# Reordering ScalarE's weight conversions and PSUM reads in the prologue of a GRU and FitzHugh-Nagumo scan

## The chip, the cores and the metric

The kernel runs on the 8 cores of one Trainium2 chip. Every core has a batch of 8 of the 64 sequences and its own copy of all weights; the cores exchange nothing. The metric is the device time of one execution, which is that of the slowest core, in microseconds (us).

## The reference, cut to what matters

Two scans over 64 time steps with 512 features stand one behind the other: a GRU whose state is added to its input, and a fourth-order Runge-Kutta scan that takes the first one's result as its drive.

```
gi = x @ W_ih + b_ih                    # does not depend on the state
gh = h @ W_hh + b_hh
r = sigmoid(i_r + h_r);  z = sigmoid(i_z + h_z);  n = tanh(i_n + r * h_n)
h = (1 - z) * n + z * h
x1 = x + h                              # the drive of the second scan
dq = q - q**3 / 3 - p + drive + tanh(q) @ coupling.T + bias      # 4 times a step
dp = EPSILON * (q + ALPHA - BETA * p)
q, p = clip(rk4(q, p));  out = x1 + q
```

W_ih and W_hh are 512 x 1536, coupling is 512 x 512, all fp32.

## The kernel before, in words

Features lie on the 128 partitions, in KC = 4 tiles of 128. Every fp32 weight is scaled and split into two fp16 parts: **ScalarE** makes the high part (`high_weights`, an ACTIVATE with Copy on 128x512), then **VectorE** makes the low part from the raw weight and the high part (`low_weights`). TensorE multiplies with both.

**Prologue.** Weights arrive in pieces of 256 KB, four for each gate, in `GATE_ORDER`: input weights (ih) of gate 0 (reset) and gate 2 (candidate), state weights (hh) of gates 0 and 2, then ih and hh of gate 1 (update), and behind them the coupling matrix. All transfers are issued by SyncE in this order on one queue. TensorE's order is fixed (lines 308 to 331):

- four input items (`input_item`), each of 24 matmuls of 256 columns, into the banks x_b0, x_b1, cur00, cur01: the inputs of gates 0 and 2 for the first half of the steps;
- the state sums of gates 0 and 2 into rn_b;
- `update_rows` for gate 1: 48 matmuls of 64 columns (the first 8 steps) into cur10. It waits for the low parts of ih gate 1 (`wih_lo_done`, 12);
- the state sums of gate 1 into z_b, tile by tile behind the low parts of hh gate 1;
- `update_rows` for later steps, 48 matmuls of 192 columns, into x_b0 and x_b1 ("the later rows" below). The banks must be free (`gi_done`, 2);
- `stage(0)`, the first product of tanh(q) with the coupling matrix, which waits for all low parts of the coupling (`cpl_lo_done`, 4), and in its second half for `tl_done`, the low part of tanh(q) (line 703). With it the recurrence begins.

ScalarE also reads the input sums out of PSUM (`input_gates(n)`, lines 397 to 404, with bias; two ACTIVATEs of 128x256 for each item; `update_gates`, lines 406 to 413, four of 128x64 in the prologue) and computes the sigmoids and tanh of step 0 (`reset_gate`, `candidate`, `update_gate`). VectorE computes the gates' sums (`reset_low` and others), `keep` (zd), `new_h` (h), and in line 623, a helper, most else. GpSimd computes rhn, npre and the sum x1 of step 0. Every engine executes its own list in order; all waits are on semaphores that are written by hand. Nothing plans the order at build time.

**Recurrence.** 64 steps, each with four stages of 32 matmuls of 32 columns and the GRU's state sums between them. The first product's result is read by VectorE into `part` (line 741, recorded as line 623); the first `part` of a core is used below as the mark of where its prologue ends.

Of the kernel before, what the change touches and what calls it, by code (L numbers as in the profile page):

```python
# [48 lines left out]

def gru_fhn(nc, x, cond, w_ih, w_hh, vecs_in, coupling, out):  # L50
    _, NX, KC, CX = x.shape
    B = cond.shape[2]
    HALF_T = CX // B
# [51 lines left out]
    with ctx:  # L105
# [75 lines left out]
        def flat(t):  # L181
            return t[:, :, :].rearrange("p k b -> p (k b)")
# [7 lines left out]
        def gate_features(gate):  # L190
            return slice(gate * KC * P, (gate + 1) * KC * P)
# [194 lines left out]
        def _(act):  # L386
            def high(o, a, scale, done):
                nc.scalar.activation(o, a, ACT.Copy, scale=scale).then_inc(done, 1)
# [8 lines left out]
            def input_gates(n):  # L397

                act.wait_ge(gi_sum, 2 * n + 2)
                for j in range(2):  # L400
                    row = ITEM_ROWS[n] + j
                    last = nc.scalar.activation(gi[:, 0, row, :], item_banks[n][:, j * CX:(j + 1) * CX], ACT.Identity,
                                                bias=gi_bias[:, row:row + 1], scale=X_INV)
                last.then_inc(gi_done, 1)

            def update_gates(bank, rows, cols, sums):
                act.wait_ge(gi_sum, sums)
                width = cols.stop - cols.start
                for j, i in enumerate(rows):
                    row = ROW_Z + i  # L410
                    last = nc.scalar.activation(gi[:, 0, row, cols], bank[:, j * width:(j + 1) * width], ACT.Identity,
                                                bias=gi_bias[:, row:row + 1], scale=X_INV)
                last.then_inc(gi_done, 1)
# [8 lines left out]
            def reset_gate(g):  # L422
                act.wait_ge(r1_done, g + 1)
                nc.scalar.activation(flat(r), flat(r1), ACT.Sigmoid).then_inc(r_done, 1)

            def candidate(g):
                act.wait_ge(npre_done, g + 1)
                nc.scalar.activation(flat(n_gate), flat(npre), ACT.Tanh).then_inc(n_done, 1)

            def update_gate(g):  # L430
                act.wait_ge(z1_done, g + 1)
                nc.scalar.activation(flat(zg), flat(z1), ACT.Sigmoid).then_inc(zg_done, 1)
# [28 lines left out]
            def high_weights(of, gate):  # L461
                to, source, arrived, done = (wih[0], wih_raw, wih_in, wih_hi_done) if of == "ih" else (whh[0], whh_raw, whh_in, whh_hi_done)
                for k in range(KC):
                    act.wait_ge(arrived[gate][k], 16)
                    high(to[:, k, gate_features(gate)], source[:, k, gate_features(gate)], W_SCALE, done)

            for i, (of, gate) in enumerate(GATE_ORDER):
                high_weights(of, gate)
                if i == 2:
                    input_gates(0)  # L470
                    input_gates(1)
                elif i == 3:
                    input_gates(2)
                    input_gates(3)
                elif i == 4:
                    reset_gate(0)
            candidate(0)
            for k in range(KC):
                if k == 1:
                    update_gates(cur[1][0], range(KC), FIRST_STEPS, 2 * ITEMS)  # L480
                elif k == 3:
                    update_gate(0)
                act.wait_ge(cpl_in[k], 16)
                high(cpl[0][:, k, :], cpl_raw[:, k, :], W_SCALE, cpl_hi_done)
# [136 lines left out]
        def _(dve):  # L621
# [19 lines left out]
            def reset_low(g):  # L641

                dve.wait_ge(rn_sum, g + 1)
                stt(r0[:, :, :], columns(rn_b, 1), GRU_INV, gate_cols(ROW_R, KC, g)).then_inc(r0_done, 1)

            def reset_high(g):

                dve.wait_ge(r0_done, g + 1)
                stt(r1[:, :, :], columns(rn_b, 0), GRU_INV, r0[:, :, :]).then_inc(r1_done, 1)

            def state_side_low(g):

                stt(hn0[:, :, :], columns(rn_b, 1, KC, KC), GRU_INV, hn_bias[:, :, :]).then_inc(hn0_done, 1)

            def state_side_high(g):
                dve.wait_ge(hn0_done, g + 1)
                stt(hn1[:, :, :], columns(rn_b, 0, KC, KC), GRU_INV, hn0[:, :, :]).then_inc(hn1_done, 1)
# [111 lines left out]
            def low_weights(of, gate):  # L769
                (hi, lo), source, ready, done = (wih, wih_raw, wih_hi_done, wih_lo_done) if of == "ih" else (whh, whh_raw, whh_hi_done, whh_lo_done)  # L770
                cols = gate_features(gate)
                for k in range(KC):
                    dve.wait_ge(ready, (0, 2, 1)[gate] * KC + k + 1)
                    low(lo[:, k, cols], source[:, k, cols], W_SCALE, hi[:, k, cols], done)
# [4 lines left out]

            for i, (of, gate) in enumerate(GATE_ORDER):  # L780
                low_weights(of, gate)
                if i == 4:
                    dve.wait_ge(hn_bias_done, 1)
                    dve.wait_ge(gi_done, 2)
                    reset_low(0)
                    state_side_low(0)
                    reset_high(0)
                    state_side_high(0)
# [124 lines left out]
```

## Time and profile before

| | |
|---|---|
| median of 3 runs | 469.49 us (469.24 to 473.42) |
| profiled execution | 470.11 us |
| span of its slowest core (core 0), first to last instruction | 468.2 us |
| spans of the 8 cores | 463.3 to 468.2 us |
| mean granted TensorE clock of the cores | 0.972 to 0.991 |
| granted clock in 33 to 38 us | 0.60 or less on cores 0, 1, 5, 6; 0.96 to 1.00 on cores 2, 3, 4, 7 |
| first matmul, end of the sums of gates 0 and 2, core 0 | 14.57, 28.9 us |
| busy on core 0: PE, DVE, ACT, POOL | 413.1, 430.4, 295.7, 222.5 us |

The profiled execution's time is 1.9 us above the span of its slowest core. The chain that ended last has TensorE with 78% and VectorE with 12% of the span, nearly all of it in the recurrence. The prologue is its first ninth.

### The profile page before, as it was taken

What the parts mean: (1) busy time and instruction counts of PE and PEld (TensorE: products, weight loads), DVE (VectorE), ACT (ScalarE), POOL (GpSimd) and SP (SyncE); (2) the same over time, 40 slices, a digit from 0 to 9 for tenths busy, and PEclk for the clock granted to TensorE, in tenths of its full rate; (3) what the DMA queues carried; (4) which work ended last, traced back from release to release, by engine and by line L of the source; (5) the groups of instructions that cost most, each with busy time, mean ns of one, the idle gap of its engine ahead of it and who ended that gap; (6) DMA issues with size and microseconds to landing.
All of it is one profiled execution on the core that took longest, in us unless ns stands there. A gap on an engine that the chain in (4) does not pass through costs nothing.

```text
span 468.2 us, 37349 instructions; the slowest of 8 cores (463.3 to 468.2 us)
## 1 busy us (share of the span) xinstructions
PE 413.1 (88%) x14672; PEld 401.9 (86%) x14672; DVE 430.4 (92%) x3429; ACT 295.7 (63%) x2043; POOL 222.5 (48%) x914
## 2 busy tenths in 40 slices
PE   0779988999999999999998998889988899888894
PEld 0669888999999999999998988889988889888894
DVE  2667999999999999999999999999999999999996
ACT  3774656666666666666666666666666666666663
POOL 0002665544554455445445555455545555455553
PEclk9988799999999999999999899999999999999996
DMA  7980000000000000000000000000000000000000
GB/s 143 321 259 2 6 5 2 4 15 1 2 1 5 7 1 1 1 13 1 1 1 3 15 1 1 1 13 1 1 2 0 13 1 1 1 13 1 1 1 13
DMA packets 5839, 10.27 MB, mean 22 GB/s; under 512 B 896, under 2 KB 1920, under 8 KB 5760
## 3 DMA queue, kind: packets, MB, share of 16 engines
q1 hardware_dynamic: 5760, 9.47, 7.1%
q14 instruction: 60, 0.49, 0.4%
q8 instruction: 19, 0.31, 0.3%
HBM read 8.42 MB, written 1.05 MB: 20 GB/s over the span
## 4 chain that ended last, share of the span: by engine, by line
PE 78%; DVE 12%; ACT 3%; issue 3%; DMA 2%; SPq 1%; POOL 0%; POOLq 0%
PE cur L287 42%; PE rn_b L261 10%; PE rn_b L263 10%; PE x_b L231 6%; PE z_b L261 4%; PE z_b L263 4%; DVE part L623 3%; ACT mov L442 3%; DVE q L623 3%; DMA wih_raw<-in_w_ih 2%; DVE mov L703 2%; DVE lin L623 1%; PE cur L231 1%; DVE wih_lo L623 1%; DVE base L623 1%
## 5 line engine op out<-in xcount | busy, mean ns | idle before, releaser
L287 PE MATMUL cur<-mov,cpl_lo 128*128 128x32 f16 x4096 | 143.6, 177 | 33.0 <-ACT mov L442 33.0
L287 PEld LDWEIGHTS cur<-mov,cpl_lo 128*128 128x128 f16 x4096 | 122.6, 96 | 39.0 <-ACT mov L442 38.4
L287 PE MATMUL cur<-mov,cpl_hi 128*128 128x32 f16 x4096 | 147.0, 177 | 1.0 <-DVE mov L703 1.0
L287 PEld LDWEIGHTS cur<-mov,cpl_hi 128*128 128x128 f16 x4096 | 125.8, 96 | 1.7 <-DVE mov L703 1.4
L261 PE MATMUL rn_b<-hmov,whh_lo 128*128 128x32 f16 x2048 | 118.5, 176 | 0.0
L263 PE MATMUL rn_b<-hmov,whh_hi 128*128 128x32 f16 x2048 | 118.5, 176 | 0.0
L442 ACT ACTIVATE mov<-q 128x16 f16<-128x16 f32 x384 | 79.6, 207 | 55.1 <-DVE q L623 55.1
L261 PEld LDWEIGHTS rn_b<-hmov,whh_lo 128*128 128x128 f16 x2048 | 108.5, 96 | 0.0
L263 PEld LDWEIGHTS rn_b<-hmov,whh_hi 128*128 128x128 f16 x2048 | 108.3, 95 | 0.0
L703 DVE TENSOR_TENSOR mov<-t,mov 128x16 f16<-128x16 f32 x512 | 91.5, 179 | 5.4
L623 DVE SCALAR_TENSOR_TENSOR part<-cur,base 128x16 f32<-128x16 f32 x512 | 86.4, 174 | 10.1 <-PE cur L287 9.5
L527 POOL TENSOR_TENSOR zs<-zs,zterm 128x32 f32<-128x32 f32 x192 | 48.6, 253 | 67.0 <-ACT zterm L391 66.9
L443 ACT ACTIVATE t<-q 128x16 f32<-128x16 f32 x384 | 76.5, 199 | 0.0
L261 PE MATMUL z_b<-hmov,whh_lo 128*128 128x32 f16 x1024 | 60.1, 177 | 1.1 <-DVE whh_lo L623 0.8
L263 PE MATMUL z_b<-hmov,whh_hi 128*128 128x32 f16 x1024 | 60.0, 177 | 0.0
L623 DVE SCALAR_TENSOR_TENSOR q<-cur,part 128x16 f32<-128x16 f32 x384 | 58.8, 169 | 0.0
L442 ACT ACTIVATE mov<-qraw 128x16 f16<-128x16 f32 x128 | 26.6, 208 | 50.4 <-DVE qraw L623 50.4
L261 PEld LDWEIGHTS z_b<-hmov,whh_lo 128*128 128x128 f16 x1024 | 54.6, 96 | 1.7 <-DVE whh_lo L623 1.3
L263 PEld LDWEIGHTS z_b<-hmov,whh_hi 128*128 128x128 f16 x1024 | 54.6, 96 | 0.0
L527 POOL TENSOR_TENSOR lin<-lin,lin_term 128x32 f32<-128x32 f32 x192 | 48.2, 251 | 9.7 <-DVE hn L623 0.4
L623 DVE SCALAR_TENSOR_TENSOR v<-sq,q 128x32 f32<-128x32 f32 x256 | 51.4, 201 | 0.0
L717 DVE TENSOR_TENSOR sq<-q 128x32 f32<-128x32 f32 x256 | 50.8, 198 | 0.0
(80 smaller groups left out, 812.7 us busy)
## 6 DMA issues: line engine op xcount, KB each, us to landing
wih_raw<-in_w_ih SPq DMA_DIRECT2D x12, 256.0 KB, 8.7
whh_raw<-in_w_hh SPq DMA_DIRECT2D x12, 256.0 KB, 9.4
xr<-in_x SPq DMA_DIRECT2D x2, 512.0 KB, 9.9
cpl_raw<-in_coupling SPq DMA_DIRECT2D x4, 256.0 KB, 11.5
out<-y SPq DMA_DIRECT2D x8, 128.0 KB, 2.1
vecs<-in_vecs SPq DMA_DIRECT2D x1, 14.0 KB, 2.0
h<-in_cond SPq DMA_DIRECT2D x1, 16.0 KB, 7.4
```

Of the source, the lines that this page charges most:

```text
L231: last = nc.tensor.matmul(out_cols, wp, xp, start=start and k == e == 0, stop=False, skip_group_check=True)
L261: nc.tensor.matmul(slot[:, WITH_LOW_WEIGHTS], whh[1][:, k, m * P:(m + 1) * P], hmov[:, k, WITH_LOW_WEIGHTS], start=first and i == k == 0, ...
L263: last = nc.tensor.matmul(slot[:, WITH_HIGH_WEIGHTS], whh[0][:, k, m * P:(m + 1) * P], hmov[:, k, WITH_HIGH_WEIGHTS], start=False, stop=Fa ...
L287: return nc.tensor.matmul(slot[:, cols], wp[:, k, m * P:(m + 1) * P], t[:, k, cols], start=start, stop=False, skip_group_check=True)
L442: nc.scalar.activation(mov[n % 2][:, k0:k1, HI], src[:, k0:k1, :], ACT.Tanh).then_inc(th_done, 1)
L443: nc.scalar.activation(t32[:, k0:k1, :], src[:, k0:k1, :], ACT.Tanh).then_inc(t32_done, 1)
L527: return nc.gpsimd.tensor_tensor(flat(o), flat(a), flat(b), op)
L623: return nc.vector.scalar_tensor_tensor(out=o, in0=a, scalar=k, in1=b, op0=op0, op1=op1)
L703: nc.vector.tensor_tensor(mov[n % 2][:, k0:k1, LO], t32[:, k0:k1, :], mov[n % 2][:, k0:k1, HI], ALU.subtract).then_inc(tl_done, 1)
L717: nc.vector.tensor_tensor(flat(sq), flat(q[s]), flat(q[s]), ALU.mult).then_inc(sq_done, 1)
```

## The change

ScalarE's list in the prologue is put into another order, and one group of VectorE's moves with it. No instruction is added or taken away, and the lists of TensorE, GpSimd and SyncE stay as they are.

- The four conversions of hh gate 2 now stand ahead of `input_gates(0)` and `input_gates(1)`.
- The conversions of ih gate 1 and hh gate 1 now stand ahead of `input_gates(2)` and `input_gates(3)`.
- `reset_gate(0)` moves from behind ih gate 1 to behind the first coupling conversion, `candidate(0)` behind the second.
- On VectorE the four sums for `reset_gate` move from behind ih gate 1 to behind hh gate 1.

```
--- before.py
+++ after.py
@@ ScalarE @@
             for i, (of, gate) in enumerate(GATE_ORDER):
                 high_weights(of, gate)
-                if i == 2:
+                if i == 3:
                     input_gates(0)
                     input_gates(1)
-                elif i == 3:
-                    input_gates(2)
-                    input_gates(3)
-                elif i == 4:
-                    reset_gate(0)
-            candidate(0)
+            input_gates(2)
+            input_gates(3)
             for k in range(KC):
                 if k == 1:
+                    reset_gate(0)
+                elif k == 2:
+                    candidate(0)
                     update_gates(cur[1][0], range(KC), FIRST_STEPS, 2 * ITEMS)
                 elif k == 3:
                     update_gate(0)
@@ VectorE @@
             for i, (of, gate) in enumerate(GATE_ORDER):
                 low_weights(of, gate)
-                if i == 4:
+                if i == 5:
                     dve.wait_ge(hn_bias_done, 1)
                     dve.wait_ge(gi_done, 2)
                     reset_low(0)
```

ScalarE's list in the program before, from the conversions of hh gate 0 to the first one of the coupling (an arrow points from the operands to the tile written; x4 is four instructions):

```order
 L388 ACTIVATE whh_hi<-whh_raw 128x512 x4
 L402 ACTIVATE gi<-x_b,gi_bias 128x256 x4
 L388 ACTIVATE whh_hi<-whh_raw 128x512 x4
 L402 ACTIVATE gi<-cur,gi_bias 128x256 x4
 L388 ACTIVATE wih_hi<-wih_raw 128x512 x4
 L424 ACTIVATE r<-r 128x32
 L388 ACTIVATE whh_hi<-whh_raw 128x512 x4
 L428 ACTIVATE n_gate<-npre 128x32
 L388 ACTIVATE cpl_hi<-cpl_raw 128x512
```

The same place in the changed program, from hh gates 0 and 2 to the last conversion of the coupling:

```order
 L388 ACTIVATE whh_hi<-whh_raw 128x512 x8
 L402 ACTIVATE gi<-x_b,gi_bias 128x256 x4
 L388 ACTIVATE wih_hi<-wih_raw 128x512 x4
 L388 ACTIVATE whh_hi<-whh_raw 128x512 x4
 L402 ACTIVATE gi<-cur,gi_bias 128x256 x4
 L388 ACTIVATE cpl_hi<-cpl_raw 128x512
 L424 ACTIVATE r<-r 128x32
 L428 ACTIVATE n_gate<-npre 128x32
 L411 ACTIVATE gi<-cur,gi_bias 128x64 x4
 L432 ACTIVATE zg<-z 128x32
```

(One cpl_hi row stands between r and n_gate, one between gi and zg, and one behind zg; they read like the row shown.) The reads of the cur banks moved from ahead of the eight conversions of gate 1 to behind them.

VectorE's list as a difference, from the low parts of gates 0 and 2 to the sums of the update gate:

```order
 L623 SCALAR_TENSOR_TENSOR wih_lo<-wih_raw,wih_hi 128x512 x4
-L623 SCALAR_TENSOR_TENSOR r<-rn_b,gi 128x32
-L623 SCALAR_TENSOR_TENSOR hn<-rn_b,hn_bias 128x32
-L623 SCALAR_TENSOR_TENSOR r<-rn_b,r 128x32
-L623 SCALAR_TENSOR_TENSOR hn<-rn_b,hn 128x32
 L623 SCALAR_TENSOR_TENSOR whh_lo<-whh_raw,whh_hi 128x512 x4
+L623 SCALAR_TENSOR_TENSOR r<-rn_b,gi 128x32
+L623 SCALAR_TENSOR_TENSOR hn<-rn_b,hn_bias 128x32
+L623 SCALAR_TENSOR_TENSOR r<-rn_b,r 128x32
+L623 SCALAR_TENSOR_TENSOR hn<-rn_b,hn 128x32
 L623 SCALAR_TENSOR_TENSOR cpl_lo<-cpl_raw,cpl_hi 128x512
 L623 SCALAR_TENSOR_TENSOR z<-z_b,gi 128x32
```

The four small sums of the reset gate now stand behind the low parts of hh gate 1.

## Rows read from the trace of the kernel before

**Rows 1.** Spans of cores, and their mean granted TensorE clock.

```profile
core 0: 468.2 us, clock 0.972
...
core 3: 465.5 us, clock 0.986
```

**Rows 2.** Chain that ended last, core 0, 27 to 42 us: start, length, what.

```profile
27.38 0.84 ACT gi L402 x2
...
28.77 1.62 DVE wih_lo L623 x3
...
32.41 2.60 DVE whh_lo L623 x4
...
35.45 5.96 PE x_b L231 x48
```

**Rows 3.** Waits of core 0, 0 to 62 us: total, times, longest.

```profile
PE cur L231 <- DVE wih_lo L623: 2.4, 1, 2.4
```

**Rows 4.** ScalarE's instructions in order of time, core 0: start, length, what.

```profile
22.14 0.84 ACT L402 ACTIVATE gi<-x_b,gi_bias 128x256 f32<-128x256 f32 x2 [1.18 <-PE x_b L231]
22.87 2.18 ACT L388 ACTIVATE whh_hi<-whh_raw 128x512 f16<-128x512 f32 x4
...
31.63 0.23 ACT L424 ACTIVATE r<-r 128x32 f32<-128x32 f32 x1 [1.34 <-DVE r L623]
...
34.48 0.90 ACT L411 ACTIVATE gi<-cur,gi_bias 128x64 f32<-128x64 f32 x4
35.27 1.15 ACT L388 ACTIVATE cpl_hi<-cpl_raw 128x512 f16<-128x512 f32 x2
```

**Rows 5.** GpSimd in order of time, core 0: the candidate's input.

```profile
32.34 0.25 POOL L575 TENSOR_TENSOR npre<-rhn,gi 128x32 f32<-128x32 f32 x1
```

**Rows 6.** Transfers of whh_raw, core 0: issues (durations in ns, first to last start), landing.

```profile
L215 SPq DMA_DIRECT2D whh_raw<-in_w_hh x12: 445/590/710, 8.7 to 18.2; - x12
...
DMA to landing us min/median/max: 8.2/9.4/11.3
```

**Rows 7.** VectorE in order of time, core 0.

```profile
35.78 0.19 DVE L623 SCALAR_TENSOR_TENSOR z<-z_b,z 128x32 f32<-128x32 f32 x1
35.94 1.29 DVE L623 SCALAR_TENSOR_TENSOR cpl_lo<-cpl_raw,cpl_hi 128x512 f16<-128x512 f32 x2
37.15 0.18 DVE L670 TENSOR_TENSOR zd<-zg,hmn 128x32 f32<-128x32 f32 x1
...
39.00 0.17 DVE L703 TENSOR_TENSOR mov<-t,mov 128x16 f16<-128x16 f32 x1
...
42.11 0.31 DVE L623 SCALAR_TENSOR_TENSOR part<-cur,base 128x16 f32<-128x16 f32 x2 [2.46 <-PE cur L287]
...
49.41 0.22 DVE L703 TENSOR_TENSOR mov<-t,mov 128x16 f16<-128x16 f32 x1
...
50.09 0.32 DVE L623 SCALAR_TENSOR_TENSOR part<-cur,base 128x16 f32<-128x16 f32 x2
```

**Rows 8.** Length, busy (PE, PEld, DVE, ACT, POOL), PEclk, DMA share, GB/s: core 0, core 3.

```profile
32.60:39.40 6.80, 5.95 (x69) 5.25 (x66) 6.45 (x20) 5.68 (x23) 1.10 (x3) 0.50 0.07 26
...
32.60:39.40 6.80, 5.75 (x97) 5.33 (x94) 6.49 (x19) 5.68 (x22) 1.08 (x4) 1.00 0.07 25
```

**Rows 9.** Two later-row matmuls, core 0; first later-row matmul and first `part`, core 3.

```profile
38.60 0.37 PE L231 MATMUL x_b<-xhi,wih_hi 128*128 128x192 f16 x1
38.76 0.37 PE L231 MATMUL x_b<-xlo,wih_hi 128*128 128x192 f16 x1
...
35.42 0.24 PE L231 MATMUL x_b<-xhi,wih_hi 128*128 128x192 f16 x1
...
40.24 0.30 DVE L623 SCALAR_TENSOR_TENSOR part<-cur,base 128x16 f32<-128x16 f32 x2 [0.44 <-PE cur L287]
```

**Rows 10.** Two stretches of 7.03 us in the recurrence, core 0, columns as in Rows 8.

```profile
56.16:63.19 7.03, 6.19 (x223) 5.93 (x221) 6.88 (x54) 3.95 (x31) 4.61 (x18) 0.76 0.01 3
63.19:70.22 7.03, 6.19 (x230) 5.91 (x228) 6.95 (x54) 4.16 (x33) 4.75 (x18) 1.00 0.02 6
```

## The prediction

> **What bounds the kernel now.** I read the spans of the cores first [rows 1]: they lie 2.7 us apart at two granted clocks, so what matters is the slowest core, core 0. The chain of waits came next. In the recurrence, from 42 us on, it runs through TensorE and VectorE in a pattern that the change doesn't touch. In the prologue it passes the place of the change [rows 2]: ScalarE reads the last two rows of the cur banks (27.38), only then converts ih gate 1, VectorE follows with its low parts, and TensorE waits 2.4 us for them [rows 3]. Then hh gate 1 takes its turn behind ih gate 1 in the same way (low parts 32.41 to 35.01), and the 48 later rows take 5.96 us to 41.41 [rows 2]. Stage 0 stands behind them, and VectorE can read its result into the first `part` at 42.11, after 2.46 us of idling [rows 7]. So TensorE's list bounds the prologue here, and a TensorE that is late because ScalarE did reads between conversions.
>
> From that `part` to the end is 468.2 - 42.11 = 426.1 us on core 0, and 465.5 - 40.24 = 425.3 us on core 3 [rows 1, 7, 9]: the rest is alike, so the prologue's end sets most of the difference between cores.
>
> The clock was the third view. In 32.6 to 39.4 us core 0 was granted 0.50 (the 1.2 GHz level) and core 3, with the same lists, 1.00 (2.4 GHz) [rows 8]. Before it fell TensorE had idled for 2.4 us [rows 3]. At the low level two 192-column matmuls start 0.16 us apart; on core 3 all 48, stage 0 behind them included, took 40.24 - 35.42 = 4.82 us [rows 9].
>
> **The change, part by part.** No instruction is added, so what is to be found is when each chain ends under the new order.
>
> *Conversions of gate 1.* They now wait only for their data. The last piece of hh gate 1 is issued at 18.2 and lands at most 11.3 us later, 29.5 us [rows 6]. It is ScalarE's to convert at once, if ScalarE isn't late. It isn't: hh gate 2 ends at about 23.5 (its pieces arrive one gate ahead of ih gate 1's), four reads at (22.87 - 22.14) / 2 = 0.365 us each end at about 25.0, and four conversions at (2.18 - 0.63) / 3 = 0.52 us each bring it to 27.1 [rows 4], where the first piece of hh gate 1 has just come. For hh gate 2 and the pieces before the last I have no landing of their own; I space them by 256 KB at some 320 GB/s, 0.8 us, back from 29.5. An error there is hidden unless it is over 1 us.
>
> *TensorE.* The sums of gates 0 and 2 end at 28.9 as before (their low parts are made earlier than before). The low parts of ih gate 1 end at about 28.2, so the 2.4 us of waiting go. The 48 short rows take 1.4 us to 30.3, the low part of the last hh piece is ready at 29.5 + 0.63 + 0.1 + 0.69 = 30.9, its tile of sums ends at 31.2, and the later rows start at 31.2 instead of 35.45. At full clock they and stage 0 take 4.82 us [rows 9]: TensorE would allow a `part` at 36.0.
>
> *ScalarE and VectorE to the first part.* This is what is late next. Behind the last hh conversion (next slot at 29.5 + 0.52 = 30.05) stand:
> - the four reads of cur, now paid here: 4 x 0.365 = 1.46, to 31.5;
> - the first coupling conversion, 0.52, to 32.0, then the reset gate, whose sums VectorE has ended at 31.3;
> - the candidate waits for GpSimd's npre, 0.96 us from the reset gate's start (31.63 to 32.59 in [rows 4, 5]); with the wake-up it starts at 33.05. The second coupling conversion lies inside this wait and leaves about 0.4 us of it idle;
> - four reads of 64 columns, started 0.12 later, ended 0.90 after that [rows 4], at 34.07;
> - VectorE's two sums of the update gate, 0.19 each with their gaps, and the next low part starts at 34.5. In the trace zd starts 1.21 us after that (35.94 to 37.15) [rows 7]: 35.7, instead of 37.15;
> - from zd on all is as before: the second low part of tanh starts 39.00 - 37.15 = 1.85 later, and in step 1, where nothing else is in the way, `part` starts 50.09 - 49.41 = 0.68 after that [rows 7]. So `part` starts at 38.25.
>
> The coupling's transfers are hidden: from 32.6 the DMA share is 0.07 [rows 8], and the last coupling conversion comes at 34.7. The last low part of the coupling ends about 1.05 us behind zd, at 36.8, ahead of the low parts of tanh (37.75), so it isn't the bound either. GpSimd's sum x1 lies inside the 1.85.
>
> *The sum.* 36.0 by TensorE, 38.25 by ScalarE and VectorE: the later decides. 42.11 - 38.25 = 3.9 us less; I take 3.8, a tenth off for the wake-ups at two new waits (candidate, update gate). The ends: if the last piece lands after the median 9.4 us [rows 6], at 27.6, ScalarE's own list ends its conversions at 29.2 instead of 30.05, and the gain is 4.7; if the reads cost their full 0.42 us each without overlap (0.2 us more) and the waits 0.2 each more, it is 3.2.
>
> A row and a rule differ a little on the reads. Eight reads with a bias stand in the new chain; [rows 4] give 0.365 and 0.20 us (0.79 / 4) a piece. The Trainium skill, "ScalarE: Activation LUTs", section "What ACT_TABLE_LOAD costs", puts such an ACTIVATE with a bias operand at about 280 ns + 0.833 ns a column with 93 ns of overlap, an estimate of 0.40 and 0.24 us. By it the sum would be 0.3 us later. The rows of this kernel go first.
>
> In the profiled execution that makes 470.11 - 3.8 = 466.3. The median of the runs is 0.6 us below the profiled one, so **465.7 us** is my number, -0.8%. Core 3 gains less: the `part` at 40.24 was already at full clock, its own ScalarE chain ends near 38.6, and 38.6 + 425.3 = 463.9 stays below core 0's 464.4.
>
> **The rivals.**
>
> *The clock falls all the same* (0.14). Four of the eight cores kept the full clock through the same 2.4 us gap and four lost it, so it isn't a matter of this gap alone. At the low level the later rows take 48 x 0.16 = 7.7 us, 31.2 to 38.9, and with stage 0 (0.9) `part` comes at 39.8: a gain of 2.3, 467.2 us. Against it: TensorE is nearly without a gap from the first matmul at 14.57 to the end of the later rows. The Trainium skill, "TensorE: Matmul & The Clock Gate", section "What's actually happening", says that the low rate is the default, which activity releases, and that the monitor runs freely and doesn't begin anew with a kernel. By the first half no core falls in the later rows, by the second a core may still do so by chance; that four of eight fell agrees with it.
>
> *The gain is that of a core at full clock* (0.05). If the slowest core of the timed runs has the full clock in the prologue, it goes from 40.24 to 38.65, 1.6 us: 467.9. For it: core 3 lies within 3 us of core 0. Against: a slowest core at full clock would have given about 40.4 + 426.1 + 1.9 = 468.4 before, and the fastest of the runs shown is 469.24.
>
> *The recurrence gets shorter too* (0.12). Its length differs by 0.8 us between cores 0 and 3. The clock fell again on core 0 soon after the prologue: [rows 10] show a stretch with 0.76. If that drop is a consequence of the one in the later rows, both go, and the gain is 3.8 + 0.8 or more: 464.8 and below.
>
> *Slower* (0.03). TensorE now has its idle time at the very door of the recurrence: from the end of the later rows, 35.2, to the last low part of the coupling at 36.8, 1.6 us. If that makes the clock fall there and stay low, the recurrence pays. The price: two neighbouring stretches of equal length have 223 matmuls at clock 0.76 and 230 at 1.00 [rows 10], 3% or 0.2 us for 3.4 us at the low level, 0.06 us for one. The 3.8 us are eaten up after 63 us of low clock more than now, and the whole would be 1% slower after 140 us more. On core 0 (1 - 0.972) x 2 x 468.2 = 26 us are low now. I see nothing that would multiply that, as the matmuls of the recurrence hardly depend on the level.
>
> The change does do what it says, as the lists are in order and by hand.
>
> **How the numbers follow.** Forecast 0.66, the rivals 0.14, 0.05, 0.12 and 0.03. The forecast's own range is 469.49 - 4.7 and - 3.2, with 0.2 for the scatter of runs: 464.6 to 466.5. To leave out no more than 2 in 10, the range takes in the low-clock rival and most of the shorter recurrence: 464.2 to 468.0 us. Within 1% of 469.49 (464.8 to 474.2; 1% is about what a measurement of this kernel can tell from no change) lie most of the forecast and the second and third case. Faster by over 1% are the shorter recurrence and a sliver of the forecast, 0.20; slower by over 1% a part of the last, 0.02; the same 0.78.
>
> **What would show it.** Right: TensorE's wait for wih_lo behind the rn_b sums gone; the later rows start near 31.2 on core 0 at a granted clock of 1.00; TensorE then waits for cpl_lo for over 1 us; ScalarE waits for npre (about 0.4 us); zd starts near 35.7 and `part` near 38.3; the rest 425 to 426 us. Wrong: a `part` that is still released by TensorE's later rows, a zd that hasn't moved (then the reads behind the conversions cost more than the conversions gained), or a rest beyond 427 us.

## The result and the profile after

| | before | changed |
|---|---|---|
| median of 10 runs | 469.76 us (469.06 to 473.42) | 466.91 us (466.04 to 467.27) |
| profiled execution | 470.11 us | 466.04 us |
| span of its slowest core | 468.2 us (core 0) | 464.3 us (core 4) |
| first `part` of that core | 42.11 us | 39.00 us |
| from there to its end | 426.1 us | 425.3 us |

The ratio is 0.9928, with a 95% interval of 0.9908 to 0.9949: 0.7% faster, some 3.4 us of 469.76; the plain difference of the medians is 2.85 us. That is within 1%, and 0.4 to 1.0 us short of the forecast 3.8.

The spans of the cores of the changed kernel, with their mean granted TensorE clock; they stand against [rows 1]:

```profile
core 0: 463.1 us, clock 0.993
...
core 3: 463.7 us, clock 0.987
core 4: 464.3 us, clock 0.987
core 5: 462.8 us, clock 0.980
...
core 7: 462.4 us, clock 0.980
```

The spread shrank from 4.9 to 1.9 us. Another core is the slowest, and why is in the chain of waits of core 4, in 20 to 42 us (start, length, what):

```profile
17.95 12.17 DMA whh_raw<-in_w_hh
30.14 0.63 ACT whh_hi L388
30.77 1.46 ACT gi L402 x4
32.22 0.52 ACT cpl_hi L388
32.74 0.13 ACT r L424
...
33.00 0.58 POOL rhn L527
...
33.94 0.23 ACT n_gate L428
34.17 0.83 ACT gi L411 x4
35.02 0.20 DVE z L623
...
35.95 0.68 DVE cpl_lo L623
36.63 0.11 DVE zd L670
```

Where [rows 2] had TensorE's later rows as the longest piece, there is now one transfer, the last quarter of hh gate 1, and behind it ScalarE, GpSimd and VectorE in turn. TensorE isn't in it between 18 and 38 us. The core whose last hh conversion starts latest (30.14) is the slowest.

TensorE's waits on core 4, 0 to 45 us (total, times, longest); they stand against [rows 3]:

```profile
PE cur L287 <- DVE cpl_lo L623: 1.7, 1, 1.7
PE z_b L261 <- DVE whh_lo L623: 0.7, 1, 0.7
```

The 2.4 us for wih_lo are gone, and a new wait of 1.7 us for the coupling's low parts stands ahead of stage 0. VectorE at the end of the prologue, core 4, against [rows 7] (start, length, instruction, idle time before it and its cause):

```profile
35.35 1.28 DVE L623 SCALAR_TENSOR_TENSOR cpl_lo<-cpl_raw,cpl_hi 128x512 f16<-128x512 f32 x2
36.55 0.18 DVE L670 TENSOR_TENSOR zd<-zg,hmn 128x32 f32<-128x32 f32 x1
...
38.41 0.17 DVE L703 TENSOR_TENSOR mov<-t,mov 128x16 f16<-128x16 f32 x1
...
39.00 0.31 DVE L623 SCALAR_TENSOR_TENSOR part<-cur,base 128x16 f32<-128x16 f32 x2
```

The first `part` no longer waits idle for TensorE (2.46 us in [rows 7]); it comes 0.59 us behind the last low part of tanh. Three stretches of core 4 (length, busy time of PE, PEld, DVE, ACT, POOL, then granted clock, DMA share, GB/s) tell of the clock, against [rows 8]:

```profile
31.77:36.50 4.73, 4.12 (x54) 3.89 (x50) 2.29 (x7) 4.17 (x17) 1.08 (x3) 1.00 0.24 77
36.50:39.00 2.50, 1.12 (x35) 1.00 (x36) 2.19 (x13) 1.14 (x9) 0.97 (x3) 1.00 0.00 0
39.00:42.10 3.10, 3.10 (x123) 3.10 (x120) 2.28 (x20) 1.28 (x10) 1.50 (x7) 0.51 0.03 8
```

The later rows run at 1.00, the 2.4 GHz level, on all eight cores, where four had been at 0.50 before. On core 4 the clock falls only after TensorE's idling at 36 to 38 us, into the recurrence, and the rest took 425.3 us; four more cores (2, 3, 5 and 7) fell there too.

### The profile page after: what moved, and what is told of

It is laid out like the page before. It is cut to its first block, busy times and chain, and to the rows that moved or that the text cites. A ratio compares the mean times of both kernels' runs of the same rounds, so it can differ in the third digit from the quotient of the medians.

```text
span 464.3 us, 37349 instructions; the slowest of 8 cores (462.4 to 464.3 us)
## 1 busy us (share of the span) xinstructions
PE 410.1 (88%) x14672; PEld 399.3 (86%) x14672; DVE 429.8 (93%) x3429; ACT 295.8 (64%) x2043; POOL 221.5 (48%) x914
## 3 DMA queue, kind: packets, MB, share of 16 engines
HBM read 8.42 MB, written 1.05 MB: 20 GB/s over the span
## 4 chain that ended last, share of the span: by engine, by line
PE 76%; DVE 10%; ACT 4%; SPq 3%; issue 3%; DMA 3%; POOL 0%; POOLq 0%; DVEq 0%
PE cur L287 43%; PE rn_b L263 11%; PE rn_b L261 11%; PE z_b L261 5%; PE z_b L263 5%; PE x_b L231 3%; SPq L215 3%; DVE part L623 3%; ACT mov L442 3%; DMA whh_raw<-in_w_hh 3%; DVE q L623 2%; DVE lin L623 1%; DVE mov L703 1%; DVE z L623 1%; DVE base L623 0%
```

## The experiments

Two measures are used beside the ratio. One is the time from the start of the last hh gate 1 conversion on ScalarE to the first `part` on VectorE, both on the same core: it doesn't depend on when the data land. The other is the mean span of all undisturbed cores of all runs (cores with a mean granted clock of 0.96 or more over the execution; the others, where there is a profile of them, had long stretches at 0.81, see the last section). The bound of 0.96 lets through a core that is at 0.81 for only some 10 us: in the three profiles whose labels end in `_again` all eight cores were, from 22 to 25 us on until 31 to 40 us, and no core is left out there. The runs were made on three chips (second_only to after_gap, woven to stops_filled, the three `_again`), each with its own runs of the kernel before.

| kernel | median, ratio (95%) | mean span of undisturbed cores, less that of before |
|---|---|---|
| second_only | 466.56, 0.9954 (0.9937 to 0.9971) | 463.40 - 465.71 = -2.3 |
| first_only | 469.56, 1.0008 (0.9992 to 1.0023) | +0.1 |
| before_filled | 468.25, 0.9979 (0.9964 to 0.9995) | -0.5 |
| after_gap | 468.91, 0.9998 (0.9985 to 1.0012) | -1.2 |
| woven | 466.15, 0.9906 (0.9889 to 0.9924) | 461.11 - 465.17 = -4.1 |
| woven_reads | 466.81, 0.9917 (0.9897 to 0.9937) | -3.7 (6 cores only) |
| reads_doubled | 468.44, 0.9964 (0.9947 to 0.9981) | -1.2 |
| stops_filled | 470.11, 0.9993 (0.9975 to 1.0011) | -0.7 |
| changed_again | 466.20, 0.9916 (0.9903 to 0.9930) | 462.84 - 466.28 = -3.4 |
| woven_again | 464.48, 0.9885 (0.9870 to 0.9900) | 461.48 - 466.28 = -4.8 |
| woven_reads_again | 465.83, 0.9904 (0.9889 to 0.9919) | -4.0 |

### Which of the two moves brings the gain

**second_only**: the reads of x_b stay where they were.

```
             for i, (of, gate) in enumerate(GATE_ORDER):
                 high_weights(of, gate)
-                if i == 3:
+                if i == 2:
                     input_gates(0)
                     input_gates(1)
```

> Only the reads of cur are moved behind the conversions of gate 1; the reads of x_b stay ahead of the conversions of hh gate 2. Theory ORDER (the gain is that the conversions of gate 1 no longer stand behind the reads of cur, which wait for TensorE): the whole gain stays, ScalarE is only 0.1 us later at ih gate 1 and still ahead of the landing of hh gate 1, so the last hh conversion starts on landing and the first part comes 8.9 us behind it, 466.3 to 467.3 us. Theory BOTH MOVES (each move brings a share): some 1 to 1.5 us of the 3.4 are missing, 468 us.

Measured: 466.56 us. From the last conversion to the first `part` it takes 8.86 to 8.90 us on the cores that are late (29.68 to 38.58 on core 2, 29.57 to 38.43 on core 6), and undisturbed cores gain 2.3 us. The second move alone has the changed kernel's prologue, and its time lies where ORDER put it. By the ratio it doesn't: 0.9954 is a gain of 2.2 us, where 0.9928 and 0.9916 of the changed kernel are 3.4 and 3.9, each against its own chip's runs of before, and 1.2 us missing is what BOTH MOVES forecast. The two kernels were never run on one chip, so for the second move as the cause speak the prologue, which is the same, and first_only below; a share of the first move isn't excluded by the times.

**first_only**: the kernel before, with only the reads of x_b behind hh gate 2.

```
-                if i == 2:
+                if i == 3:
                     input_gates(0)
                     input_gates(1)
-                elif i == 3:
                     input_gates(2)
                     input_gates(3)
```

> Only the reads of x_b are moved behind the conversions of hh gate 2; everything else as in the kernel before. Theory ORDER: nothing is gained, since the last read of cur still waits for TensorE's sums at 27.4 and the conversions of gate 1 stand behind it: 469.8 us within 0.3%, first part of the slowest core 41 to 42.5. Theory BOTH MOVES: 468 us.

Measured: 469.56 us, a ratio of 1.0008, and a first `part` at 41.76 us on the slowest prologue. Nothing is gained by the first move by itself: the last read of cur still holds up the conversions of gate 1.

### Is it the order, or the clock?

**before_filled**: the kernel before, TensorE's gap filled.

```
+            for _ in range(80):
+                nc.tensor.matmul(z_b[:, 0:64], wih[0][:, 0, 0:P], xhi[:, 0, 0, 0:64], start=True, stop=False, skip_group_check=True)
             pe.wait_ge(wih_lo_done, 3 * KC)
             update_rows(cur[1][0], range(KC), FIRST_STEPS)
```

> The kernel before with 80 more matmuls of 64 columns (their result is overwritten, none is used) in TensorE's 2.4 us gap ahead of the short rows. The order of ScalarE is untouched. Theory CLOCK (a good part of the gain is the clock that the gap lost on half of the cores): no core falls below 1.00 in the later rows, all take 4.8 us from their start to the first part, slowest part 40.4, and the time is 1.5 to 1.8 us less, 468.1 us. Theory NO CLOCK (the clock falls for other reasons): again some cores at 0.50 in the later rows and 469.8 us.

Measured: 468.25 us, 1.0 us less than before by the ratio, 0.5 us on the mean core. Neither theory had it, though CLOCK's 468.1 us was met: the clock was kept on five cores, and on three (1, 4 and 6) it fell in the later rows although TensorE had had no gap. Those three took 6.47 us from the first later row to `part`, the others 4.82. What is left ahead of the fall are the four short stops among the state sums of gate 1, where TensorE waits for one low part of hh gate 1 after the other (core 6: 1.0 us in all); the five cores that kept the clock had them too (0.8 to 1.1 us).

**stops_filled**: those stops filled too.

```
             for k in range(KC):
+                for _ in range(11):
+                    nc.tensor.matmul(cur[1][1][:, 0:64], wih[0][:, 0, 0:P], xhi[:, 0, 0, 0:64], start=True, stop=False, skip_group_check=True)
                 pe.wait_ge(whh_lo_done, 2 * KC + k + 1)
```

> The kernel before with its 2.4 us gap filled as in before_filled, and 11 more matmuls of 64 columns (0.3 us, result overwritten, none used) ahead of each of the four waits inside the update gate's state sums. Three of eight cores had still lost the clock in the later rows with the gap filled alone. Theory STOPS (the four short stops, 1.1 us in all, among 32-column matmuls are enough to lose it): no core falls below 1.00 in the later rows, slowest part 40.5, 1.6 us less than before, 467.7 us. Theory CHANCE (the clock falls by something TensorE's idling doesn't explain): again 2 to 4 cores at 0.50 in the later rows, 468.3 us.

Measured: 470.11 us. The clock is nearly as STOPS had it, the time not. No core was at 0.50 in the later rows; six took 4.82 us to `part`, two (0 and 1) ran at 0.81 and took 5.59. These two, at 468.2 and 468.1 us, are the slowest cores, and with such cores in the runs of before as well the ratio shows nothing (0.9993). The undisturbed cores gain 0.7 us. The added matmuls cost time themselves: the later rows start 2.0 to 3.2 us behind the start of the last hh conversion, against 1.9 to 2.0 us in the kernel before, which is a part of what is missing from the 1.6 us expected.

**after_gap**: the changed kernel, the gap put back.

```
+            pe.wait_ge(gi_done, 4)
             pe.wait_ge(wih_lo_done, 3 * KC)
             update_rows(cur[1][0], range(KC), FIRST_STEPS)
```

> The changed kernel with one more wait on TensorE: the short rows also wait for the fourth read of item sums (gi_done 4, at about 31.5), which puts a gap of some 2.6 us back into TensorE at the old place. Theory CLOCK: about half of the cores fall to 0.50 during the later rows, which start at about 33.3 and take up to 6.8 us with stage 0 instead of 4.8, so the slowest first part comes at 40 to 41.5 and the time is 468.5 us, most of the gain gone. Theory ORDER ALONE: the cores keep 1.00, TensorE allows a part at 38.1 to 38.5, hidden behind ScalarE's chain, and the time stays within 0.3 us of the changed kernel's.

Measured: 468.91 us, a ratio of 0.9998. The whole gain in the kernel's time is gone; the undisturbed cores keep 1.2 us of theirs. Core 5 of its profile shows it: TensorE's waits in 20 to 40 us, and the stretches in the gap and 0.3 us behind it:

```profile
PE cur L231 <- ACT gi L403: 2.9, 1, 2.9
```

```profile
28.90:32.00 3.10, 0.48 (x17) 0.48 (x18) 2.11 (x7) 2.90 (x9) 0.00 (x0) 1.00 0.95 294
32.30:35.30 3.00, 3.00 (x66) 2.96 (x63) 0.96 (x4) 2.10 (x9) 1.02 (x3) 0.50 0.22 85
```

After a gap of 2.9 us the clock was at 0.50; that was so on five of the eight cores (gaps of 2.5 to 3.9 us; 1.1 to 2.6 on the three that kept it), here in the short rows and state sums, whose length went from 2.2 to as much as 3.4 us. TensorE then bounds `part` again (4.8 us behind the first later row on core 7, at 39.93). The profile parts the two costs: from the last conversion to `part` it takes 8.9 us in the changed kernel, 9.2 with the gap at full clock, and 10.4 to 10.5 with the gap and the clock lost. So the gap by itself costs 0.3 us here and the clock 1.2 more. The profiled execution is the fastest of the ten (467.2), so how late `part` came in the slower ones isn't shown.

Taken together, counting cores that were granted 0.50 in the 3 us ahead of the later rows or in them: with gap and stops 5 of 8 (before) and 4 of 8 (first_only), with the stops alone 3 of 8, with the gap alone 5 of 8, with neither 0 of 8 (stops_filled), and 0 of 64 in the eight profiles of the kernels that have the changed order or a later one (26 of these were at 1.00 there and 38 at 0.81). That the gap can cost the clock is shown: put back into the changed order, it took it from five of eight cores. For the stops the case is weaker. It rests on 3 of 8 against 0 of 8, one profile each on two chips, and stops remain in the changed order, up to two in place of four. On core 0 of the changed kernel they are as long in all as the four on core 6 of before_filled, and it kept 1.00, as did the seven others of that profile (waits of core 0 there; total, times, longest):

```profile
PE z_b L261 <- DVE whh_lo L623: 1.1, 2, 0.9
```

So what made those three cores fall isn't settled. What the new order takes away for certain is the gap.

### Is the new bound what the prediction says?

**reads_doubled**: the reads of cur made twice.

```
+        again = sb("again", [P, 4, CX])
...
                 for j in range(2):
                     row = ITEM_ROWS[n] + j
+                    if n >= 2:
+                        nc.scalar.activation(again[:, 2 * n - 4 + j, :], item_banks[n][:, j * CX:(j + 1) * CX], ACT.Identity,
+                                             bias=gi_bias[:, row:row + 1], scale=X_INV)
```

> The changed kernel with each of the four reads of cur made twice, the second time into a scratch tile that nothing uses. Theory CHAIN: four more reads of 0.365 us stand in the chain, the part comes 8.86 + 1.46 = 10.3 us behind the start of the last hh conversion, 468.3 us, half of the gain gone. Theory READS HIDDEN: as the changed kernel.

Measured: 468.44 us, and 10.32 us from the last conversion to `part` (29.00 to 39.32 on core 5, 29.40 to 39.72 on core 7) against 8.86. Four reads more, 1.46 us more: the reads stand in the chain at full price.

**woven_reads**: the reads of cur in ScalarE's waits for data.

```
                 for k in range(KC):
+                    if (of, gate) == ("hh", 1) and k in (1, 3):
+                        input_gates(2 if k == 1 else 3)
                     act.wait_ge(arrived[gate][k], 16)
...
-            input_gates(2)
-            input_gates(3)
```

> Only the reads of cur are moved into ScalarE's waits for data among the hh gate 1 conversions; all else as in the changed kernel. Theory CHAIN: the four reads leave the chain (1.46 us), but the reset gate then waits for VectorE's sums behind the last low part, which gives 0.5 to 0.7 us back to the cores: part 8.2 to 8.4 us behind the start of the last hh conversion plus what this starts later (0 to 0.7 us), 466.3 us, a gain of 0.5 on the changed kernel. Theory READS HIDDEN (they cost nothing where they stand): no difference to the changed kernel.

> The reads of cur among the hh gate 1 conversions once more. Theory CHAIN: the part comes 7.9 us behind the start of the last hh conversion instead of 8.9, undisturbed cores 0.5 to 1.0 us below the changed kernel's. Theory READS HIDDEN: no difference to the changed kernel.

Measured: 466.81 and 465.83 us; 7.91 us from the last conversion to `part` (29.64 to 37.55 on core 2 of the first run), 0.95 us less than the changed kernel; the first expectation had 8.2 to 8.4 and 466.3 us. On one chip its undisturbed cores are 462.84 - 462.29 = 0.55 us below the changed kernel's.

**woven**: also the small steps in another order. On ScalarE `reset_gate(0)` and `update_gates` stand ahead of the coupling, `candidate(0)` and `update_gate(0)` behind its first conversion; on VectorE the reset gate's sums stand ahead of the last low part of hh gate 1, and this is the order behind it:

```
             dve.wait_ge(gi_done, 5)
             update_low(0)
             update_high(0)
             low_coupling(0)
             dve.wait_ge(state0_done, 2)
             keep(0)
             new_h(0)
             low_coupling(1)
             low_coupling(2)
             low_coupling(3)
```

> The changed kernel, in which ScalarE's reads of cur fill its waits for data (one item behind the first, one behind the third conversion of hh gate 1), the short rows are read before the coupling's conversions, the reset gate's sums stand on VectorE ahead of the last low part of hh gate 1, and the update gate's sums, zd and h ahead of the coupling's low parts. Theory CHAIN (the changed kernel's prologue ends 8.9 us behind the start of the last hh conversion by ScalarE's and VectorE's list, while TensorE would allow it at 1.6 + 4.8 = 6.4 us): TensorE's later rows bound the part again, it comes 6.4 to 6.8 us behind that start, 2.1 to 2.4 us less than the changed kernel, 464.6 us, a ratio of 0.988 to before. Theory LANDING (the transfers of the coupling bound): the part comes no earlier than the last coupling landing plus conversion, low part and tanh work, about 1 us less than the changed kernel, 465.9 us.

> The woven order once more. Theory CHAIN (TensorE's later rows bound the first part, 6.4 to 6.8 us behind the start of the last hh conversion instead of 8.9): undisturbed cores 1.6 to 2.2 us below the changed kernel's, 4 us below the kernel before. Theory LANDING: no more than 1 us below the changed kernel.

Measured: 466.15 and 464.48 us. On the four cores of the first run at full clock `part` comes 6.6 to 6.8 us behind the last conversion, as CHAIN had it, and 4.82 to 5.11 behind the first later row: TensorE bounds it again on core 0, and on the other three VectorE's list ends 0.1 to 0.3 us later. The first run's 466.15 against 464.6 expected goes with its other four cores, at 0.81, two of which are its slowest (463.4 and 463.6 us); the undisturbed cores gain the 4 us. ScalarE on core 5 of woven_again, in order of time:

```profile
27.41 0.82 ACT L402 ACTIVATE gi<-cur,gi_bias 128x256 f32<-128x256 f32 x2
28.13 1.14 ACT L388 ACTIVATE whh_hi<-whh_raw 128x512 f16<-128x512 f32 x2
29.17 0.83 ACT L402 ACTIVATE gi<-cur,gi_bias 128x256 f32<-128x256 f32 x2
29.88 0.64 ACT L388 ACTIVATE whh_hi<-whh_raw 128x512 f16<-128x512 f32 x1
30.44 0.23 ACT L424 ACTIVATE r<-r 128x32 f32<-128x32 f32 x1
31.30 0.93 ACT L411 ACTIVATE gi<-cur,gi_bias 128x64 f32<-128x64 f32 x4 [0.63 <-PE cur L231]
```

and VectorE there, where `part` waits for TensorE again:

```profile
37.50 0.31 DVE L621 SCALAR_TENSOR_TENSOR part<-cur,base 128x16 f32<-128x16 f32 x2 [0.31 <-PE cur L287]
```

Of the 1.6 to 2.2 us expected these cores show 462.84 - 461.48 = 1.4, and `part` comes 7.0 to 8.0 us behind the last conversion instead of 6.4 to 6.8. All eight cores were at 0.81 ahead of the later rows, and four of them in these rows too (5.6 us to `part` instead of 4.8). LANDING falls: the coupling's conversions (32.10 to 34.54) didn't wait for data. The woven order beats both kernels: 464.48 us beside 466.20 of the changed kernel and 470.05 of the kernel before, all on one chip.

**changed_again**:

> The changed kernel once more, beside the two below on one chip. Averaged over all runs and all cores at an undisturbed clock (mean granted clock of the execution 0.96 or more) the span should be 2.2 to 2.4 us below that of the kernel before, as with the second move alone, while the slowest of eight cores gains 2.5 to 3.4 us.

Measured: 466.20 us, ratio 0.9916; undisturbed cores 3.4 us below before, more than the 2.2 to 2.4 expected. The mean core of before was at 466.28 on this chip, 0.6 us above the chip of second_only, and that of the changed kernel at 462.84, 0.6 us below second_only. The profile shows one thing that differs here. All eight cores of the changed kernel were at 0.81 in the dense part of the prologue (core 0 and core 4, columns as above):

```profile
25.00:31.00 6.00, 6.00 (x163) 5.73 (x161) 5.09 (x12) 5.60 (x13) 0.57 (x1) 0.81 1.01 288
25.00:31.00 6.00, 6.00 (x164) 5.80 (x163) 4.59 (x12) 5.20 (x12) 0.20 (x1) 0.81 1.00 296
```

From the last conversion to `part` it took 8.85 to 8.89 us all the same, since ScalarE and VectorE bound it. The kernel before is bound there by TensorE's later rows, which take 0.8 us more at 0.81. If it was at 0.81 there as well, 0.8 of the 1.1 us are explained; no profile of it was taken on that chip, so this isn't shown.

## Why the prediction was right, and where it wasn't

**The mechanism** was the one that took place. TensorE's wait for wih_lo is gone, the later rows start at 31.77 on the slowest core (31.2 forecast), TensorE then waits 1.7 us for the coupling (over 1), the chain passes ScalarE, GpSimd and VectorE. Doubling the reads and taking them out of it moved the end of this chain by 1.46 and 0.95 us, so it is the bound.

**The chain, term by term**, core 4: four reads 30.77 to 32.22, 1.45 (1.46 forecast); from the reset gate's start to the candidate's 32.62 to 33.94, 1.32 (1.05); the reads of 64 columns end 1.04 behind it (1.02); to the coupling's low part 0.37 (0.43); to zd 1.20 (1.21); to the low part of tanh 1.86 (1.85); to `part` 0.59 (0.68). From the last conversion 8.86 us against 8.75. The term that missed is the way from the reset gate to the candidate. GpSimd's rhn took 0.57 us where it had taken 0.25 before, beside a low part of the coupling that now runs on VectorE (last section). I had taken a duration from a place with an idle neighbour to a place with a busy one.

**The landing** was the mis-sized term. I took 29.5 us from the slowest core before, and called it the worst. It is the worst of one core. Before the change the slowest core was the one that lost the clock; now it is the one whose last piece lands last, 30.14 in the profile, 12.2 us after its issue. A maximum over eight cores has to be taken over the new bound, not carried over from the core that was slowest under the old one. This cost 0.6 us, and `part` came at 39.00 instead of 38.25.

**The rest** took back as much: 425.3 us instead of core 0's 426.1. The forecast had left core 0's rest as it was. The drop of the clock behind the prologue was still there (0.51 in 39.0 to 42.1), so the rival in which both drops go didn't come about as told; but cores with a rest of 425 us now set the end. How long the rest is goes roughly with how often the clock falls to 0.50 between the prologue and the last 20 us. In the profile of before the cores with no such fall (4 and 7) took 424.8 and 424.9 us, those with one or two 425.2 to 425.6, and core 0, with three, 426.1. In the changed kernel the cores with none (0, 1 and 6) took 424.9 to 425.3 us, core 4 has one, and cores 5 and 7, with three, took 426.2 and 425.7. One core of second_only (1) took only 425.3 with three. So a fall cost some 0.1 to 0.4 us, where [rows 10] had given 0.2. That the 0.8 us of the rest made good the 0.75 us by which `part` was late is luck: the forecast had neither.

**From the profiled execution to the median.** 466.3 was forecast for it, 466.04 came. To get to a median I took the 0.6 us by which before's profiled execution lay above its three runs, and applied it to the changed kernel. Its profiled execution turned out to be the fastest of ten, 0.9 us below their median. That step has no ground: one execution's place among its runs says nothing of another kernel's. It made an error of 1.5 us, of which 0.3 were made good by the profiled execution itself; this is the 1.2 us between 465.7 and 466.91.

**Core 3**: 38.6 and 463.9 us forecast, 38.65 and 463.7 measured. A core that had kept the clock gains 40.24 - 38.65 = 1.6 us, by the order alone. How closely it was met is in part luck, as it hangs on when that core's data land in one execution.

**The rivals.** The clock in the later rows was kept on all eight cores, so the first didn't occur. I had weighed it by the 2.4 us gap alone, and counted four cores that lost the clock; a fifth, core 4, had lost it ahead of the later rows (0.50 from 30.5 to 33). The runs show that the gap can cost the clock, and leave open what else can. Slower by way of the recurrence didn't occur: the idle time moved to the door of the recurrence and the clock fell there on five cores, at a price that stayed small (above). The two views of a read with a bias are settled by 1.45 us for four: [rows 4] were right to 0.01. The estimate worked out from the Trainium skill, "ScalarE: Activation LUTs", section "What ACT_TABLE_LOAD costs", 1.60 us for four, was 0.15 too high here.

## What to carry to other kernels

When an in-order engine both makes what others wait for and reads what others have made, put the reads where it would wait for data anyway, and not between two pieces that are ready; here the order alone brought some 1.6 us, and another 2 us on a core where waits of TensorE had been followed by the loss of the full clock. After such a move find the new bound before the size: list the chain behind the last arrival, double one of its links and take one out, and take the maximum over the cores anew. What the chain then shows can be moved again: the same reads placed in the waits, with the gates' sums ahead of the coupling's low parts, took off a further 1.7 us.

## What the runs showed of the hardware

**GpSimd is slower beside VectorE's low parts.** GpSimd and VectorE, core 4 of the changed kernel (start, length, instruction, idle time before it):

```profile
33.00 0.57 POOL L527 TENSOR_TENSOR rhn<-r,hn 128x32 f32<-128x32 f32 x1 [29.94 <-ACT r L424]
```

```profile
32.77 0.69 DVE L623 SCALAR_TENSOR_TENSOR cpl_lo<-cpl_raw,cpl_hi 128x512 f16<-128x512 f32 x1 [0.86 <-ACT cpl_hi L388]
```

The same rhn took 0.25 us before, at 32.00 on core 0, where VectorE was idle until 32.41; on all eight cores of the changed kernel it took 0.57 beside a low part, and on all eight of before 0.25 with VectorE idle. The time hangs on how much of the low part is left: rhn ends 0.1 us behind it each time, and on seven cores of woven_reads, where it started 0.39 us into the low part instead of 0.23, it took 0.40. The Trainium skill, "GPSIMD Engine Reference", section "1. Specifications", says that GpSimd shares its SBUF interfaces with VectorE and contends with instructions that have two SBUF inputs, as these low parts have; the trace agrees, with 0.3 us here.

**The clock can fall with no gap ahead of it.** In before_filled four waits of some 0.3 us among 32-column matmuls were followed by a fall to 0.50 on three of eight cores; with the stops filled on none. Two waits of the same 1.1 us in all were followed by no fall in the changed kernel, so the stops aren't shown to be the cause.

**A third reading of the granted clock.** In eight of the thirteen profiles some cores were granted neither 1.00 nor 0.50 but 0.81 for long stretches. Core 2 of woven, two of the stretches (columns as above):

```profile
60.00:80.00 20.00, 17.97 (x678) 17.49 (x675) 19.66 (x161) 12.46 (x95) 11.43 (x45) 0.81 0.01 3
80.00:100.00 20.00, 18.81 (x685) 18.34 (x681) 18.85 (x160) 12.77 (x95) 10.04 (x42) 0.81 0.04 11
```

and the spans and mean clocks of the cores of that execution:

```profile
core 0: 461.5 us, clock 0.983
core 1: 461.0 us, clock 0.986
core 2: 463.4 us, clock 0.926
core 3: 462.0 us, clock 0.926
core 4: 460.7 us, clock 0.984
core 5: 461.7 us, clock 0.987
core 6: 463.6 us, clock 0.926
core 7: 462.2 us, clock 0.923
```

In the five profiles in which it lasted over 100 us it came in pairs of cores (0 and 1, 2 and 3, and so on), other pairs in other runs: one pair in two of them, two or three in the others; on core 2 of woven it lasted from 22 to 183 us. In the three `_again` profiles it came on all eight cores, for 8 to 15 us. By the mean clocks of its cores the kernel before had it too: on the chip of woven its undisturbed cores had a mean span of 465.17 us, the others 467.54. The later rows take 5.6 us to `part` at 0.81 and 4.8 at 1.00. The Trainium skill, "TensorE: Matmul & The Clock Gate", section "Seeing it yourself", tells of a current limiter that takes a whole die of four cores to 13/16, 0.81, once a third core runs dense matmuls. The level agrees. The extent agrees in reads_doubled (cores 0 to 3) and in the three `_again` profiles (both dies whole). In woven one pair of each die had it while the other kept 1.00; there it differs, and the measurement decides.
